# Running the attention chain of the second layer in one stretch, with its tile pairs and the shared expert behind it

### Which function is being tuned?

```
x = x + 0.5 * _L1_ffn_ref(_layernorm(x), ...)   # 32 experts of width 96, top 6, shared expert of width 192
x = x + _L1_attn_ref(_layernorm(x), ...)        # A = sum over tokens of K/|K| * V;  Y = (A * Q) @ W_out.T + b_out + X
x = x + 0.5 * _L1_ffn_ref(_layernorm(x), ...)   # the same expert weights

scores = sigmoid(x @ gate_w);  topk_w, topk_i = top_k(scores, 6);  topk_w = topk_w / sum(topk_w)
routed = sum over the six of topk_w * (silu(x @ wg) * (x @ wu)) @ wd
shared = silu(x @ sg) * (x @ su) @ sd
```

### What was edited?

The steps of the chain move: stats0 to turn1 come two steps earlier, and everything from `rest` (the attention's later four tiles) to the slots stands at step 22, in one go. The shared expert of jobs 2 and 3 goes into pieces beside steps 25 to 32 of the chain, and that of job 1 beside steps 14 to 21; `shared_alone` is gone, and other PSUM banks are used for the pieces. Rank, slots, places and row of job 1 move from ahead of the first tile pair to beside pairs 0 to 8. The gathered rows are added on another schedule (`gathers`), and GpSimd's waits that hold two DMAs in flight stay for scatter 1 and gather 2 alone. `add_out` and the norm's statistics alternate by halves. The matching edits on ScalarE, and functions on VectorE that are split in two with the same operations, are left out here.

```diff
@@ -71,12 +71,16 @@
 BIG = 16384.0
 X_RING, Y_RING, G_RING = 4, 3, 6
 IN_FLIGHT = 2
-AT = dict(stats0=15, scaled0=16, turn0=17, tile0=18, flush0=22, stats1=22, scaled1=23, turn1=24, rest=25, col=26, out=27,
-          stats=28, scaled=29, turn=30, logits=31, chosen=32, rank=33, slots=33, places=34, row=36)
+AT = dict(stats0=13, scaled0=14, turn0=15, tile0=16, flush0=20, stats1=20, scaled1=21, turn1=22, rest=22, col=22, out=22,
+          scaled=22, turn=22, logits=22, chosen=22, rank=22, slots=22, places=23, row=24, shared=25)
+ROUTE1 = dict(chosen=0, rank=2, bases=3, slots=5, places=7, row=8, weights=10, shared=14)
+GATE_AT, OUT_AT = (0, 1, 4, 5), (3, 7)
+GATE_BANK = [(4, 0, 4, 0), (4, 6, 6, 4), (4, 6, 6, 4), (4, 6, 6, 4)]
+OUT_BANK = [(2, 2), (4, 6), (4, 6), (4, 6)]
 
 
 def gathers(i):
-    return min(max((i - 4) * 9 // 4 + 1, 0) + 2 * min(max(i - 17, 0), 4), ST * K1)
+    return min(max((min(i, 15) - 2) * 9 // 4, 0) + 5 * max(i - 15, 0), ST * K1)
 NG = ST * K1
 
 
@@ -522,7 +526,7 @@
                 for t in range(ST):
                     for k in range(K1):
                         n = j * NG + t * K1 + k
-                        if j > 0:
+                        if j == 1:
                             pool.wait_ge(scattered[n % IN_FLIGHT], 16 * (n // IN_FLIGHT))
                         nc.gpsimd.indirect_dma_start(xd[s][:, :], bass.IndirectOffsetOnAxis(ap=slot_of[:, s, t, k:k + 1], axis=0),
                                                      xnt[:, s, t, :], None).then_inc(scattered[n % IN_FLIGHT], 16)
@@ -535,7 +539,7 @@
                     t, k, n = m // K1, m % K1, j * NG + m
                     if n >= G_RING:
                         pool.wait_ge(g_used, n - G_RING + 1)
-                    if j < 3 and m >= IN_FLIGHT:
+                    if j == 2 and m >= IN_FLIGHT:
                         pool.wait_ge(g_landed[(n - IN_FLIGHT) % G_RING], 16 * ((n - IN_FLIGHT) // G_RING + 1))
                     nc.gpsimd.indirect_dma_start(G[:, n % G_RING, :], None, yd[j][:, :],
                                                  bass.IndirectOffsetOnAxis(ap=slot_of[:, s, t, k:k + 1], axis=0)).then_inc(g_landed[n % G_RING], 16)
@@ -778,6 +782,8 @@
                 pe.wait_ge(NM.xn, n * ST + (q + 1) * NT)
                 if bank == AUX:
                     pe.wait_ge(NM.lo, 2 * n + q)
+                if n in ATTN_NORM and q == 0:
+                    pe.wait_ge(SH.add, 2 * s + 4)
                 if n in ATTN_NORM and q == 1:
                     pe.wait_ge(A1.qlo, 2 * s + 1)
...
+            def gate_up(j, n):
+
+                c, bank = n % SH1, GATE_BANK[j][n]
+                if n == 0:
+                    pe.wait_ge(NM.lo, 2 * FFN_NORM[j] + 2)
+                    pe.wait_ge(w_ready, SPLIT)
+                    pe.wait_ge(SH.add, 2 * j)
+                if n == 1 and j > 0:
+                    pe.wait_ge(RT.slots, j + 1)
+                    pe.wait_ge(RT.emap, j + 1)
+                if n >= 2:
+                    pe.wait_ge(SH.prod, 4 * j + n - 1 if j == 0 else 4 * j + 2)
+                if n == 3 and j > 0:
+                    pe.wait_ge(SH.add, 2 * j + 1)
+                for u in range(2):
+                    terms = [(w, x, k) for w, x in ((0, 0), (1, 0), (0, 1)) for k in range(KD)]
+                    for i, (w, x, k) in enumerate(terms):
+                        last = mm(ps[0:H1, bank + u, :], shared_w(c, w, (2 * u + k) * H1, H1), XHL[:, n // SH1, x, k, :],
+                                  start=(i == 0), stop=(i == len(terms) - 1))
+                last.then_inc(SH.gu, 1)
+
+            def shared_out(j, q):
+
+                pe.wait_ge(SH.lo, 4 * j + 2 * q + 2)
+                pe.wait_ge(SH.add, 2 * j + q)
+                for a in range(NT):
+                    terms = [(c, h, w) for h, w in ((0, 0), (0, 1), (1, 0)) for c in range(SH1)]
+                    for i, (c, h, w) in enumerate(terms):
+                        hidden = (SHI, SL)[h][0:H1, c, a * P:(a + 1) * P]
+                        last = mm(ps[:, OUT_BANK[j][q] + a // 2, (a % 2) * D:(a % 2 + 1) * D], hidden, shared_w(c, w, 4 * H1, D)[0:H1],
+                                  start=(i == 0), stop=(i == len(terms) - 1))
+                last.then_inc(SH.down, 1)
+
+            def shared(j, i):
+                if i in GATE_AT:
+                    gate_up(j, GATE_AT.index(i))
+                if i in OUT_AT:
+                    shared_out(j, OUT_AT.index(i))
...
@@ -1046,6 +1012,7 @@
                     rank(j)
                 if i == AT["row"]:
                     expert_row(j)
+                shared(j, i - AT["shared"])
...
@@ -1084,25 +1051,27 @@
             pe.wait_ge(x_ready, 4 * NB)
             convert(2)
             convert(3)
-            shared_alone(0, 0)
+            gate_up(0, 0)
+            gate_up(0, 1)
+            gate_up(0, 2)
+            shared_out(0, 0)
+            gate_up(0, 3)
+            shared_out(0, 1)
             norm(1)
-            route(1)
+            logits(1)
 
             def beside(q):
-                if 2 <= q < 8:
-                    shared(1, q - 2)
+                if q == ROUTE1["rank"]:
+                    rank(1)
+                if q == ROUTE1["row"]:
+                    expert_row(1)
+                shared(1, q - ROUTE1["shared"])
                 if q >= PAIRS:
                     chain(0, q - PAIRS)
 
-            tiles(0, 2 * PAIRS, 2, beside)
-            shared_alone(2, 2 * PAIRS)
-
-            def beside(q):
-                chain(1, q - 2 * PAIRS)
-
-            tiles(2 * PAIRS, 3 * PAIRS, 6, beside)
-            shared_alone(3, 3 * PAIRS)
-            tiles(3 * PAIRS, 4 * PAIRS, 8, lambda q: None)
+            tiles(0, 2 * PAIRS, beside)
+            tiles(2 * PAIRS, 3 * PAIRS, lambda q: chain(1, q - 2 * PAIRS))
+            tiles(3 * PAIRS, 4 * PAIRS, lambda q: None)
 
 
...
@@ -2002,8 +1926,8 @@
                     last = stt(WSL[:, k, :], WOUT[:, k, :], Acol[:, k:k + 1], WSH[:, k, :].bitcast(F32), ALU.mult, ALU.subtract)
                 last.then_inc(A1.wo, 1)
 
-            def add_out(s):
-                for h in range(ST // 2):
+            def add_out(s, q):
+                for h in range(2 * q, 2 * q + 2):
                     rows = XT[:, s, 2 * h:2 * h + 2, :].rearrange("p t d -> p (t d)")
                     dve.wait_ge(A1.y, 4 * s + h + 1)
                     tt(rows, rows, ps[:, 4 + h, :], ALU.add).then_inc(A1.add, 1)
@@ -2038,9 +1962,10 @@
                     q_lo(s, 1)
                     weights_out(s)
                 if i == AT["out"]:
-                    add_out(s)
-                if i == AT["stats"]:
-                    stats(n, 0, 2)
+                    add_out(s, 0)
+                    stats(n, 0, 1)
+                    add_out(s, 1)
+                    stats(n, 1, 2)
                 if i == AT["scaled"]:
                     scaled(n, 0, 2)
                 if i == AT["turn"]:
@@ -2048,13 +1973,17 @@
                     norm_lo(n, 1)
                 if i == AT["chosen"]:
                     chosen(j)
+                    mask_of(j)
                 if i == AT["slots"]:
                     bases(j)
+                    offsets(j)
                     slots(j)
+                    ranked(j)
                 if i == AT["places"]:
                     places(j)
                 if i == AT["row"]:
                     expert_row(j)
+                shared(j, i - AT["shared"])
 
             route0 = lambda n: lambda: route(F0, L0, n)
             route0(0)()
...
@@ -2100,42 +2032,59 @@
             slot(L0, F0, n, LAST0, n, 2 * NB + n, None, ahead)
             convert(2)
             convert(3)
+            dve.wait_ge(NM.xt, 4)
+            hidden1(0, 0)
+            hidden1(0, 1)
             for k in range(0, K1, 2):
                 weights(0, k)
-            shared_alone(0)
-            norm(1)
-            chosen(1)
-            bases(1)
-            slots(1)
-            places(1)
-            expert_row(1)
+            shared_add(0, 0)
+            hidden1(0, 2)
+            stats(1, 0, 2)
+            hidden1(0, 3)
+            shared_add(0, 1)
+            scaled(1, 0, 2)
+            norm_lo(1, 0)
+            norm_lo(1, 1)
 
             def beside(q):
-                if 2 <= q < 8:
-                    shared(1, q - 2)
-                if 9 <= q < 12:
-                    weights(1, 2 * (q - 9))
+                if q == ROUTE1["chosen"]:
+                    chosen(1)
+                if q == ROUTE1["chosen"] + 1:
+                    mask_of(1)
+                if q == ROUTE1["bases"]:
+                    bases(1)
+                if q == ROUTE1["bases"] + 1:
+                    offsets(1)
+                if q == ROUTE1["slots"]:
+                    slots(1)
+                if q == ROUTE1["slots"] + 1:
+                    ranked(1)
+                if q == ROUTE1["places"]:
+                    places(1)
+                if q == ROUTE1["row"]:
+                    expert_row(1)
```

(132 more changed lines are left out.)

### What did one profiled run look like?

The page is one execution under the profiler, slowest core; times in us unless marked ns, Lnnn a source line. Parts: engine busy times, 40 slices in busy tenths (PEclk is TensorE's granted clock), DMA queues, the critical chain, the costliest instruction groups (busy, mean ns, idle before and its releaser), DMA issues.

```text
span 1852.2 us, 22204 instructions
## 1 busy us (share of the span) xinstructions
PE 1478.8 (80%) x7192; PEld 1224.4 (66%) x7192; DVE 943.3 (51%) x1988; ACT 615.4 (33%) x1069; POOL 454.9 (25%) x451
## 2 busy tenths in 40 slices
PE   4998888888888999995489998888488888287750
PEld 3877677666676788784479986677376677276740
DVE  4767576576566466553434446544145644144333
ACT  1334534443543533431133433233133333032220
POOL 7700000000000000037065034102635102634226
PEclk7999899899998999997599998888688999688885
DMA  5690000000000000055057665213265323265444
GB/s 167 187 318 23 1 0 0 0 0 0 0 0 0 16 1 1 1 186 199 30 165 228 202 201 167 86 53 119 93 197 167 100 62 115 94 191 173 149 145 119
DMA packets 117207, 183.18 MB, mean 99 GB/s; under 512 B 12990, under 2 KB 99262, under 8 KB 115648
## 3 DMA queue, kind: packets, MB, share of 16 engines
q1 hardware_dynamic: 98368, 130.63, 22.4%
q0 software_dynamic: 18752, 51.42, 8.9%
HBM read 112.78 MB, written 90.18 MB: 110 GB/s over the span
## 4 chain that ended last, share of the span: by engine, by line
PE 50%; DMA 15%; DVE 15%; issue 12%; ACT 5%; POOL 3%; another core or an unknown queue 1%; SPq 0%; DVEq 0%; ACTq 0%; POOLq 0%
PE ps L571 16%; DMA G<-yd,slot_of 9%; PE ps L935 7%; PE ps L641 6%; DMA xd<-xnt,slot_of 5%; PE ps L943 5%; PE ps L913 2%; PE ps L707 2%; POOL G L540 2%; PE ps L584 2%; PE ps L980 2%; DVE XT L1918 1%; PE ps L923 1%; DVE HL L1569 1%; DVE S L1529 1%
## 5 line engine op out<-in xcount | busy, mean ns | idle before, releaser
L571 PE MATMUL ps<-XN,W 128*128 (+1 forms) x1488 | 366.3, 397 | 13.5 <-DVE XN L1598 11.6
L571 PEld LDWEIGHTS ps<-XN,W 128*128 128x128 f32 x1488 | 283.2, 191 | 76.8 <-DVE XN L1598 13.3
L527 POOL DMA_INDIRECT xd<-xnt,slot_of x192 | 188.2, 980 | 513.3 <-DVE slot_of L1824 412.1
L540 POOL DMA_INDIRECT G<-yd,slot_of x192 | 183.8, 957 | 304.6 <-DVE XT L1918 127.8
L935 PE MATMUL ps<-WE,xT 128*128 x1280 | 258.1, 349 | 0.0
L935 PEld LDWEIGHTS ps<-WE,xT 128*128 128x128 f32 x1280 | 225.6, 207 | 1.1
L943 PE MATMUL ps<-WE,hT 96*128 x640 | 177.4, 401 | 31.5 <-ACT hT L1313 29.9
L641 PE MATMUL ps<-HL,W 128*128 128x512 f32 x672 | 186.5, 419 | 4.6 <-DVE HL L1569 4.3
L1924 DVE TENSOR_TENSOR hid<-hid,ps 128x192 f32<-128x192 f32 x160 | 56.4, 352 | 249.8 <-ACT hid L1317 224.5
L1307 ACT ACTIVATE xT<-ps 128x512 f32<-128x512 f32 x160 | 95.3, 596 | 258.7 <-PE ps L913 234.5
L512 POOL TENSOR_SCALAR W<-stage 128x768 fp32r<-128x768 f32 (+2 forms) x29 | 25.8, 889 | 571.9 <-DMA stage<-wsh 561.8
(11 more groups left out here) (231 smaller groups left out, 1884.7 us busy)
## 6 DMA issues: line engine op xcount, KB each, us to landing
xd_in<-xd SPq DMA_DIRECT2D x160, 256.0 KB
yd<-yo SPq DMA_DIRECT2D x160, 256.0 KB
WE<-w SPq DMA_DIRECT2D x8, 1280.0 KB, 5.6
stage<-w SPq DMA_DIRECT2D x14, 384.0 KB, 3.0
stage<-wa SPq DMA_DIRECT2D x13, 256.0 KB, 2.6
xd<-xnt,slot_of POOLq DMA_INDIRECT x192
G<-yd,slot_of POOLq DMA_INDIRECT x192
x_raw<-x_in SPq DMA_DIRECT2D x1, 2048.0 KB, 8.4
```

The source lines that it names most:

```text
L527: nc.gpsimd.indirect_dma_start(xd[s][:, :], bass.IndirectOffsetOnAxis(ap=slot_of[:, s, t, k:k + 1], axis=0), xnt[:, s, t, :], None).then_i ...
L540: nc.gpsimd.indirect_dma_start(G[:, n % G_RING, :], None, yd[j][:, :], bass.IndirectOffsetOnAxis(ap=slot_of[:, s, t, k:k + 1], axis=0)).th ...
L571: last = mm(dst, l, r, start=(n == 0), stop=(n == len(passes) - 1))
```

### How fast was the old version?

| | |
|---|---|
| median of three runs | 1851.53 us |
| the profiled execution's own time; its span | 1855.65 us; 1852.2 us |
| busy share of the span: TensorE, VectorE, ScalarE, GpSimd | 80%, 51%, 33%, 25% |
| mean granted TensorE clock | 0.886 |
| the chain that ended last: TensorE, DMA, VectorE, issue | 50%, 15%, 15%, 12% of the span |

### Did it help?

Slower: a run takes 2.6% more time than it did.

The changed kernel took 1909.04 us (median of ten runs, 1894.64 to 1919.02) against 1859.83 us for the kernel before (median of ten, the three above among them): a ratio of 1.0262, with a 95% interval of 1.0218 to 1.0306, so slower by about 49 us. The profiled execution shown here took 1930.94 us.

The account below looks back on a forecast made before the run. TensorE was taken to bound most of the second layer, standing still at its seams. Waits 61, interleaved stretch's idle 18 and front 11, less 60 for chains, gave 30 us; about 10 more for shared parts: 1812 us, range 1788 to 1836.

Parts of the forecast that it names:

- some 17 steps: With slots at step 22 of the chain, the 48 scatters have some 17 steps to finish behind tile pairs.
- the third job's scatters no longer wait for one another: Freed scatters in the second layer, counted towards removing TensorE's waits of 24.9 and 36.0 us; no separate size given.
- the risk that was named: Bare chains idle 50 us each and the clock falls: 40 us more cost, about 1856 us; slower given 0.07.
- The front: Before the second layer's first tile pair: moving the second job's rank and slots behind first pairs saves 10.6 us, about 11.
- TensorE's waits for the first rows of the third and fourth job: Before these jobs' tiles TensorE waits 24.9 and 36.0 us; both waits, 61 us, were expected to go.
- The bare chain: From the attention's later tiles to the slots, without tile pairs: an estimated 30 us of idle per chain, 60 for two.
- Freed gathers: Unheld gathers of two jobs should stall less; the last spread, held but taken five a step, may stall as much more.
- The shared parts between tile pairs: Shared expert parts running between tile pairs instead of alone were to gain about 10 us more.

### Why was the prediction wrong?

**The main cause.** The kernel became about 49 us slower (1909.04 against 1859.83 us) because the change takes GpSimd's wait away from the scatters of the third and fourth expert job. Issued without a break, every 1.27 us, the 48 scatters of a job stop the tile pairs that run beside them: four pairs take 72 us. With that one wait put back and all else as changed, those four pairs take 17 us and the kernel 1821.19 us, 88 us less than the changed kernel and 0.9881 of the kernel before (0.9794 to 0.9967). The same wait taken from the old kernel, and nothing else, costs 41 us (1897.9 us).

**The step that failed.** The prediction, 1812 us, let the scatters run in the shadow of some 17 steps, and counted it as a gain that "the third job's scatters no longer wait for one another" (the fourth's do not either). It took the wait for a cost to GpSimd alone and put the effect of free scatters on TensorE at nothing; the runs put it at 88 us. Nothing in the sum, and not the risk that was named (chains that idle for 50 us at a low clock), stood for what a burst of scatters does to TensorE. The trace before had a hint of it: the first job's scatters were always free, and beside them the old kernel's TensorE does 30.37 us of work in the 50 us from 830 to 880 us. The prediction made nothing of it. It was no more than a hint, for no run held that job's scatters.

**What was right, and its sizes.** The rearrangement without free scatters does gain. With the scatters held, the kernel took 1821.19 us, 35 us below the median of the old kernel's runs beside the experiments (1856.45 us); the ratio of 0.9881 makes it 22 us, and its interval 6 to 38 us. Forecast were 40 us. That 1821 us lies inside the range meant for the whole change is partly luck, for the gain lies elsewhere than in the sum. The two traces are 31.1 us apart, of which 21.5 us come before the second layer's first tile pair and 9.6 us behind it; the sum had 11 us at the front and 29 us behind it.
- The front: forecast 11 us, from moving rank and slots of the second job behind the first tile pairs. Counted from the first job's first scatter, the first pair starts after 92.9 to 107.5 us in the four traces with these moved and after 115.7 and 117.4 us in the two without: means 99.0 and 116.5, so some 18 us, with a wide scatter.
- TensorE's waits for the first rows of the third and fourth job: forecast 61 us gained. They fall to 4 us each in the changed kernel, but there the pairs beside the scatters stand still, and the scatters are long done when those pairs have run. With the scatters held they are 11.7 and 14.5 us in place of 24.9 and 36.0, so 35 us.
- The bare chain, which is the attention's end to the slots in one go with no tile pair beside it: forecast 30 us of idle. In its 57 us TensorE idles 57 - 42.4 = 14.6 us. The rest is the clock: it was granted 0.61 of full speed on the mean, so mostly the lower of its two levels (1.2 and 2.4 GHz), after matmuls that come with gaps between VectorE's and ScalarE's steps. At full clock the 42.4 us would be an estimated 42.4 x 0.61 = 26 us, so chain and clock cost about 31 us together. The size was right, and only half of it is idle time.
- Freed gathers: forecast to stall less, without a figure. Holding them again on top of the held scatters gave 1846.49 us, 25 us more by the medians and some 11 us by the ratios, with intervals that overlap. They probably help; by how much is open.
- The shared parts between tile pairs: forecast 10 us. No run measures them alone.
- The risk on the other side, bare chains that idle for 50 us each: the idle time was 14.6 us. Its forecast was also off by a little, 1812 and 40 being 1852 and not 1856 us.

**What stays open.** With two tiny operations of GpSimd behind each free scatter (one every 1.8 us) the four pairs take 18 us again, and the kernel takes 1849.33 us. So the unbroken pace makes the stall. The number in flight does not: counted by their DMA packets, 1.2 scatters are in flight on the mean with and without the wait. What inside the chip holds TensorE's signals back was not shown. A full set of DMA engines it was not: their busy share was 0.34 beside the stalled pairs and 0.60 beside the same pairs at full speed with the scatters held. A fetch of instructions is not seen either: their DMA queues moved no packet from 1276 to 1335 us, where the pairs stood. How long a pause is needed was not tried, nor whether the first job, whose scatters are free in every kernel here, would gain by one.

### What carries over to other kernels?

A wait that looks as if it only slowed GpSimd can be what keeps the other engines going: before you take one away from a row of indirect DMAs, look in the trace for a place where such a row already runs free, and see what TensorE does beside it. Rearrange and free waits in separate steps; here the rearrangement with its free gathers gained 22 us by the ratio and 35 us by the medians, and the free scatters cost 88 us. And price a stretch without tile pairs by its clock as well as by its gaps.

### What did the runs show of the hardware?

TensorE's results reach other engines late while GpSimd issues scatters without a break: 18.3 us after the end of the transposes, 39.3 us after the end of the products, while ScalarE's signal to TensorE took 0.13 us in the same stretch. The scatters themselves were not held up: their packets were through 1.2 us after the end of the issue, on the mean. The ends in TensorE's rows are modelled, so the trace does not say whether the matmuls or their signals are late. The Trainium skill, page "Perfetto Trace Analysis", section "Tensor Engine Instruction (MATMUL, LD_WEIGHTS)", agrees that the end is an estimate, and says that the signal goes out only once PSUM has acknowledged the write, which no row shows.

The scatters freed in the changed kernel took 62 us per job in place of about 76 to 80 us with the wait back. The Trainium skill, page "SBUF — State Buffer", section "Who interferes with whom", says that a DMA never contends with a compute engine; here the same four pairs took 72 us beside free scatters and 17 us beside held ones, so the measured kernel says otherwise for a DMA's issue beside TensorE's work. Whether SBUF, of which the page speaks, has a part in it no run shows.

Free gathers did not stop the tile pairs beside them: twenty pairs took 92.6 to 93.3 us in three kernels with free gathers and 100.7 us with gathers held to two in flight; twenty earlier pairs took 89.4 to 100.6 us against 102.8 us. Those gathers also wait for a free one of six buffers, which breaks up their issue; whether this is why they do no harm was not tried.
